# Reordering the opening loads of an attention and FFN kernel, and making the next key's scores by block

**Profile.** One profiled execution on the slowest core, in us unless ns is written; L12 is line 12 of the kernel. 1 busy time (PEld: TensorE's weight loads), 2 busy tenths in 40 slices (PEclk: granted clock), 3 DMA queues, 4 the chain that ended last, 5 costly groups with the idle time before them and its releaser, 6 DMA issues.

```text
span 960.5 us, 51108 instructions
## 1 busy us (share of the span) xinstructions
PE 858.6 (89%) x22497; PEld 686.8 (72%) x22497; DVE 740.4 (77%) x1120; ACT 746.3 (78%) x1452; POOL 411.3 (43%) x686
## 2 busy tenths in 40 slices
PE   4667999999999999999999999999999999999233
PEld 2425989798987775788977866879886856887223
DVE  3449988788988877888979868878888858874366
ACT  3524989898988888888989878889888878889221
POOL 3361862011223536983223737963125548932100
PEclk9767999999999999999999999999999999999665
DMA  9831222121221111111121111121211111210000
GB/s 231 243 95 36 60 51 60 45 60 53 58 55 51 43 50 51 38 47 53 55 63 54 54 51 29 53 54 54 64 53 53 51 31 53 51 31 15 1 1 11
DMA packets 38973, 54.34 MB, mean 57 GB/s; under 512 B 8920, under 2 KB 30360, under 8 KB 38552
## 3 DMA queue, kind: packets, MB, share of 16 engines
q1 hardware_dynamic: 35840, 48.86, 18.0%
q10 hardware_dynamic: 2912, 2.22, 1.0%
HBM read 45.02 MB, written 5.77 MB: 53 GB/s over the span
## 4 chain that ended last, share of the span: by engine, by line
PE 72%; DVE 13%; ACT 5%; issue 4%; DMA 3%; POOL 2%; SPq 1%; POOLq 0%; DVEq 0%; ACTq 0%
PE banks L785 22%; PE banks L746 20%; PE banks L697 10%; PE banks L691 10%; DVE masked_scores L987 3%; DVE mx L992 3%; ACT et L880 2%; PE banks L792 2%; PE banks L823 2%; DMA turn_sb<-turn 2%; PE banks L833 1%; PE banks L766 1%; DVE top L1008 1%; PE banks L756 1%; ACT o_raw L899 1%
## 5 line engine op out<-in xcount | busy, mean ns | idle before, releaser
L880 ACT ACTIVATE et<-banks 128x512 f32<-128x512 f32 x1088 | 635.8, 601 | 64.8 <-PE banks L746 7.2
L746 PE MATMUL banks<-qst,kst 98*32 98x384 bf16 (+3 forms) x4864 | 455.7, 348 | 2.9 <-ACT et L880 2.9
L987 DVE CUSTOM_DVE_ANT_0 masked_scores<-banks,strip 128x1024 bf16<-128x1024 f32 x272 | 332.2, 1222 | 83.6 <-PE banks L697 70.4
L785 PE MATMUL banks<-et,vst 128*32 128x128 f32 x8704 | 371.8, 272 | 11.3 <-ACT o_raw L899 11.0
L992 DVE TENSOR_REDUCE mx<-banks 128x1 f32<-128x1024 f32 x240 | 293.6, 1224 | 58.6 <-PE banks L691 32.8
L785 PEld LDWEIGHTS banks<-et,vst 128*32 128x32 f32 x8704 | 284.9, 109 | 49.0 <-ACT et L880 16.4
L746 PEld LDWEIGHTS banks<-qst,kst 98*32 98x32 bf16 x4864 | 190.9, 96 | 46.8 <-ACT et L880 17.3
L691 PE MATMUL banks<-kst,qst 96*32 96x512 bf16 (+13 forms) x2560 | 206.2, 340 | 14.8 <-DVE mx L987 7.5
L697 PE MATMUL banks<-kst,qst 96*32 96x512 bf16 (+10 forms) x2496 | 206.1, 348 | 3.2 <-DVE mx L992 2.9
L1136 POOL TENSOR_SCALAR_AFFINE_SELECT et<-et 128x512 f32<-128x512 f32 x64 | 40.8, 637 | 285.9 <-ACT et L880 285.1
L691 PEld LDWEIGHTS banks<-kst,qst 96*32 96x32 bf16 x2560 | 93.1, 97 | 38.8 <-DVE mx L987 15.4
(11 more groups left out here) (143 smaller groups left out, 849.9 us busy)
## 6 DMA issues: line engine op xcount, KB each, us to landing
kst<-parts_k SPq DMA_DIRECT2D x128, 96.0 KB
kst<-parts_k SPq DMA_DIRECT2D x128, 64.0 KB
qst<-parts_q SPq DMA_DIRECT2D x128, 48.0 KB
kst<-parts_k SPq DMA_DIRECT2D x128, 32.0 KB
qst<-parts_q SPq DMA_DIRECT2D x128, 32.0 KB
parts_q<-prt SPq DMA_DIRECT2D x21, 128.0 KB, 4.5
turn_sb<-turn SPq DMA_DIRECT2D x8, 256.0 KB, 8.5
qst<-parts_q SPq DMA_DIRECT2D x128, 16.0 KB
```

The source lines that it names most:

```text
L746: ins = pe.matmul(o[32 * g:32 * g + 32, cols], kst[0:STACK_ROWS, r, v, j], qst[0:STACK_ROWS, r, v, cols], start=(cols.start == 0), stop=(c ...
L785: ins = pe.matmul(pv_bank[32 * x:32 * x + 32, out_cols], vst[:, u % 3, jb, :], et[:, g, 128 * x:128 * x + 128], start=(p == 0), stop=(p == T),
L880: act.activation(et[:, n % ETS, :], piece(m), ACT.Exp, scale=SCALE).then_inc(piece_taken, 1)
L987: dve.tensor_tensor_reduce(out=masked_scores[:, e % SLOTS, :], in0=slot(e), in1=strip[:, at:at + 1024], scale=1.0, scalar=-3.0e38, op0=ALU ...
```

**Starting point.**

| quantity | value |
|---|---|
| time, median of 3 runs | 961.03 us (959.8 to 964.41) |
| profiled execution | 962.23 us |
| its span in the trace | 960.5 us |
| TensorE busy, share of span | 89% |
| VectorE busy | 77% |
| ScalarE busy | 78% |
| GpSimd busy | 43% |
| DMA, first two of 40 slices (24 us each) | 231 and 243 GB/s |
| DMA, third and fourth slice | 95 and 36 GB/s |

**Reference program.**

```python
Q, K, V = heads(x @ Wq), heads(x @ Wk), heads(x @ Wv)      # B, H, S, 8
r = sinusoid_rel_pos(S, 8)
scores = (Q K^T + u K^T + rel_shift(Q r^T + v r^T)) / sqrt(8)
out = softmax(scores) V                                     # all heads side by side
x = layernorm(x + out @ Wo + bo)
h = silu(fp4(x) @ fp4(w_gate)^T) * (fp4(x) @ fp4(w_up)^T)
x = layernorm(x + fp4(h) @ fp4(w_down)^T)
# rel_shift pads one column and reshapes: query q sees, for keys past q + 1,
# the scores of query q + 1; the key right after the query sees a plain zero term
```

**Modification.** The first stage gets three buffers for turn instead of two. The fixed rows of stack 0 alone are loaded in the first stage; those of stacks 1 to 3 are loaded in the second stage, each ahead of its stack. The x load by token (xb) and bo move from the first stage to the start of ScalarE's second stage, ahead of the FFN weights. In the first stage ScalarE, not SyncE, loads the query rows of unit 0 and sends the last piece of QU and RA, between its token copies; SyncE loads the key rows of unit 0 as soon as all key parts have landed. VectorE copies the odd tokens, ScalarE the even ones. z is made in four blocks of 512 queries: the first in GpSimd's and VectorE's opening, the others between the units. The addition of bo to xb on GpSimd is made in four blocks too.

```diff
-            turn = sbp("turn_sb", [128, 2, 2, 512], F32)
+            turn = sbp("turn_sb", [128, 3, 2, 512], F32)
...
-                    for r in range(STACKS):
-                        sp.dma_start(kst[TYPE_ROWS:STACK_ROWS, r, :, :], a["key_stack"]).then_inc(fixed_in, 16)
+                    load_turn(2)
+                    sp.wait_ge(turned, 2)
+                    load_turn(3)
+                    load_fixed(sp, a, 0, kst, stack_in[0])
...
-                    for n in (KK, QU, RA):
-                        sp.wait_ge(parts_out[n], 64 if n == KK else 192)
-                    load_stack(sp, part_k, part_q, 0, qst, kst, stack_in[0])
+                    sp.wait_ge(parts_out[KK], 64)
+                    load_keys(sp, part_k, 0, kst, stack_in[0])
+                    sp.wait_ge(parts_out[QU], 192)
+                    sp.wait_ge(parts_out[RA], 192)
...
                 def _(act):
-                    act.dma_start(xb[:], a["L0_attn_x"].rearrange("b (t p) c -> p (b t) c", p=128)) \
-                        .then_inc(xb_in, 16)
...
                         if c >= 1:
                             by_token(2 * c - 2)
-                            by_token(2 * c - 1)
-                    for t in range(6, T):
+
+                    act.wait_ge(parts_out[QU], 144)
+                    act.wait_ge(parts_out[RA], 144)
+                    load_queries(act, part_q, 0, qst, stack_in[0])
+                    for n in (RA, QU):
+                        act.wait_ge(lo_done[n], 4 + (n == RA))
+                        c = slice(1536, S + (n == RA))
+                        for p in range(3):
+                            act.dma_start(part_q[n, :, p, :, c], prt[:, n, p, c]).then_inc(parts_out[n], 16)
+                    for t in range(6, T, 2):
                         by_token(t)
...
                 def _(dve):
+                        if c >= 1:
+                            by_token(2 * c - 1)
+                    for t in range(7, T, 2):
+                        by_token(t)
...
-                load_stack(sp, part_k, part_q, 1, qst, kst, stack_in[1])
-                load_stack(sp, part_k, part_q, 2, qst, kst, stack_in[2])
-                shift(0)
-                load_stack(sp, part_k, part_q, 3, qst, kst, stack_in[3])
+                for u in range(1, STACKS):
+                    if u == 3:
+                        shift(0)
+                    load_fixed(sp, a, u, kst, stack_in[u])
+                    load_stack(sp, part_k, part_q, u, qst, kst, stack_in[u])
...
+                act.dma_start(xb[:], a["L0_attn_x"].rearrange("b (t p) c -> p (b t) c", p=128)).then_inc(xb_in, 16)
+                act.dma_start(borow[:], a["L0_attn_bo"].rearrange("(o c) -> o c", o=1).to_broadcast([128, C])) \
+                    .then_inc(xb_in, 16)
                 act.wait_ge(w_pad, 1)
...
-                dve.wait_ge(nat_z, 1)
-                z = mx[:, :, :, 3]
-                dve.tensor_reduce(z.rearrange("p h t -> p t h"), zprod.rearrange("p t (h d) -> p t h d", h=H),
-                                  AX.X, ALU.add).then_inc(z_sum, 1)
...
+                next_score(0)
                 max_extra(0)
...
+                        if i == 4 and u in (4, 8, 12):
+                            next_score(u // 4)
...
+                next_parts(0)
                 pool.memset(shared[:, W_COLS:2 * W_COLS], 0.0).then_inc(w_pad, 1)
```

More of the change, by code:

```diff
@@ L100, in wide, with load_keys @@
     return ap.rearrange("p (n o) -> p n o", o=1).to_broadcast([shape[0], shape[1], n])
-def load_stack(sp, part_k, part_q, u, qst, kst, loaded):
-    r, h, q0 = u % STACKS, u % H, QB * (u // H)
+def load_keys(sp, part_k, u, kst, loaded):
+    r, h = u % STACKS, u % H
     rows = slice(h * DK, h * DK + DK)
@@ L111, in load_stack, with load_queries @@
             sp.dma_start(kst[at:at + n * DK, r, v, :], src).then_inc(loaded, 16)
+def load_queries(sp, part_q, u, qst, loaded):
+    r, h, q0 = u % STACKS, u % H, QB * (u // H)
     for kind in (QU, RA):
@@ L118, in load_stack, with load_fixed @@
             sp.dma_start(qst[at:at + n * DK, r, :, :], src).then_inc(loaded, 16)
+def load_stack(sp, part_k, part_q, u, qst, kst, loaded):
+    load_keys(sp, part_k, u, kst, loaded)
+    load_queries(sp, part_q, u, qst, loaded)
+def load_fixed(sp, a, r, kst, loaded):
+    sp.dma_start(kst[TYPE_ROWS:STACK_ROWS, r, :, :], a["key_stack"]).then_inc(loaded, 16)
 def program(nc, a, out):
@@ L157, in program @@
         nat_done = sem("nat_done")
-        nat_taken = sem("nat_taken")
+        nat_taken = [sem(f"nat_taken{n}") for n in range(2)]
         turned = sem("turned")
@@ L168, in program @@
         strip_clear = sem("strip_clear")
-        fixed_in = sem("fixed_in")
         with ExitStack() as pre:
@@ L199, in load_turn @@
                                 .to_broadcast([H, DK, 512])
-                            sp.dma_start(turn[:, c % 2, n, :], src).then_inc(in_turn[c], 16)
+                            sp.dma_start(turn[:, c % 3, n, :], src).then_inc(in_turn[c], 16)
                     for c in range(4):
@@ L206, in _ @@
                             load_turn(c)
-                    for r in range(STACKS):
-                        sp.dma_start(kst[TYPE_ROWS:STACK_ROWS, r, :, :], a["key_stack"]).then_inc(fixed_in, 16)
+                    load_turn(2)
+                    sp.wait_ge(turned, 2)
+                    load_turn(3)
+                    load_fixed(sp, a, 0, kst, stack_in[0])
                     for c in range(4):
-                        if c < 2:
-                            sp.wait_ge(turned, 2 * c + 2)
-                            load_turn(c + 2)
-                        for n in (KK, QU, RA):
-                            at = slice(512 * c, 512 * c + 512 + (c == 3 and n == RA))
+                        at = slice(512 * c, 512 * c + 512)
+                        sp.wait_ge(lo_done[KK], c + 1)
+                        sp.dma_start(part_k[:, :, at].rearrange("k p s -> p k s"), prt[:, KK, :, at]) \
+                            .then_inc(parts_out[KK], 16)
+                        if c == 3:
+                            break
+                        for n in (QU, RA):
                             sp.wait_ge(lo_done[n], c + 1 + (n == RA))
[L217 to L220, removed]
                             for p in range(3):
                                 sp.dma_start(part_q[n, :, p, :, at], prt[:, n, p, at]).then_inc(parts_out[n], 16)
-                    for n in (KK, QU, RA):
-                        sp.wait_ge(parts_out[n], 64 if n == KK else 192)
-                    load_stack(sp, part_k, part_q, 0, qst, kst, stack_in[0])
+                    sp.wait_ge(parts_out[KK], 64)
+                    load_keys(sp, part_k, 0, kst, stack_in[0])
+                    sp.wait_ge(parts_out[QU], 192)
+                    sp.wait_ge(parts_out[RA], 192)
                 @block.tensor
@@ L231, in by_token @@
                         if t >= 2:
-                            pe.wait_ge(nat_taken, t - 1)
+                            pe.wait_ge(nat_taken[t % 2], t // 2)
                         both = banks[:, 6 + t % 2, :].rearrange("p (k n c) -> p k n c", k=2, n=2)
@@ L269, in _ @@
                                   .to_broadcast([128, C])).then_inc(in_rest, 16)
-                    act.dma_start(xb[:], a["L0_attn_x"].rearrange("b (t p) c -> p (b t) c", p=128)) \
-                        .then_inc(xb_in, 16)
-                    act.dma_start(borow[:], a["L0_attn_bo"].rearrange("(o c) -> o c", o=1)
-                                  .to_broadcast([128, C])).then_inc(xb_in, 16)
                     def by_token(t):
                         act.wait_ge(nat_done, t + 1)
-                        act.copy(natq[:, t, :, :].rearrange("p n c -> p (n c)"), banks[:, 6 + t % 2, 0:256])
-                        act.copy(natv[:, t, :, :].rearrange("p n c -> p (n c)"), banks[:, 6 + t % 2, 256:512]) \
-                            .then_inc(nat_taken, 1)
+                        act.copy(natq[:, t, :, :].rearrange("p n c -> p (n c)"), banks[:, 6, 0:256])
+                        act.copy(natv[:, t, :, :].rearrange("p n c -> p (n c)"), banks[:, 6, 256:512]) \
+                            .then_inc(nat_taken[0], 1)
                     for c in range(4):
@@ L299, in _, with by_token @@
                 def _(dve):
+                    def by_token(t):
+                        dve.wait_ge(nat_done, t + 1)
+                        dve.tensor_copy(natq[:, t, :, :].rearrange("p n c -> p (n c)"), banks[:, 7, 0:256])
+                        dve.tensor_copy(natv[:, t, :, :].rearrange("p n c -> p (n c)"), banks[:, 7, 256:512]) \
+                            .then_inc(nat_taken[1], 1)
                     dve.memset(prt[:, RA, :, S:S + 1], 0.0).then_inc(lo_done[RA], 1)
@@ L307, in _ @@
                         dve.wait_ge(in_turn[c], 32)
-                        dve.scalar_tensor_tensor(term[:, 0, :], q, bias[:, 1:2], turn[:, c % 2, 0, :],
```

(45 more changed lines are left out.)

**Forecast.** The prediction took unit 0's extra maximum, waiting for ScalarE's copy behind the FFN weights, as the bound: near 73 us against 73.33. With later reductions nearly hidden, the sum was about 0 to -1.5 us: 959.5 us, range 952 to 967.

**Outcome.** New time over old: 1.0104, so slower.

| | before | after |
|---|---|---|
| time, median of 5 runs | 960.54 us | 970.61 us |
| ratio, with 95% interval | 1 | 1.0104 (1.0087 to 1.0121) |
| profiled execution | 962.23 us | 971.63 us |
| its span | 960.5 us | 969.9 us |
| second stage starts (first GpSimd operation) | 55.26 us | 55.36 us |

The kernel became 1.0% slower. One of the five executions of the kernel after took 2240.86 us and counts as slow; the ratio and its interval leave it out. All but 0.3 us of the 9.4 us between the two spans is there by unit 0's extra maximum, which starts 9.12 us later.

A forecast was written before the change was run, and what follows sets the result against it.

The forecast's parts named there:

- The step that failed first: Second stage's start: estimated near 52.5 us instead of 55.26, though ScalarE's remaining token copies follow twelve issues.
- The step that failed second: FFN weights in the second stage: landing 17 to 19 us after 52.5, near 70.5, behind the x load.
- The strongest way to the other side: Second stage: x load delays FFN weights its whole 14 us, maximum near 80, 968 us; slower by over 0.5%: 0.23.
- The wait for turn: First stage: VectorE's 5.20 us idle for the third piece of turn is taken away by third buffer and later loads.
- unit 0's halves: VectorE, second stage: unit 0's eight maxima were to end near 64 us instead of 70.46.
- z: Before unit 0's extra maximum: the whole reduction and its addition, 2.87 us, shrinks to an estimated 0.6.
- activations and copy: ScalarE, after the FFN weights land: 2.2 us of activations and 0.25 of copy before the extra maximum.
- everything moves with that maximum: Rest of the kernel: everything after unit 0's extra maximum shifts with it.
- the three later z reductions: After unit 0: three reductions of 0.6 us, nearly all hidden behind TensorE.
- Unit 0's stack: Before unit 0's scores: its keys load while ScalarE still sends the last query parts; before, 5.20 us after the last issue.

**Why the prediction was wrong.**

I forecast no change (959.5 us, range 952 to 967), because the last step of unit 0's row maxima, its extra maximum, would come near 73 us, where it came before (73.33). It came at 82.45, and the kernel took 970.61 us, 1.0% more than before.

**The main cause.** VectorE can't finish unit 0's maximum without a copy that ScalarE makes only when the FFN weights have landed. The change made these weights land 24.53 us after the second stage starts instead of 14.35, and did not make that stage start sooner (55.36 us against 55.26). VectorE was through with the eight halves of unit 0 at 65.6 us, 4.9 sooner than before, and with z, the score of the next key, at 66.2, and then stood for 16.28 us for that copy. In the kernel before the copy had been ready at 72.07, 1.3 us before VectorE came to it. Two things in the opening of the second stage make the wait longer, and runs show each: the x and bo loads ahead of the weights (with these alone put back into the first stage the wait was 19.40 us; with these alone moved in the kernel before it grew from 14.35 to 21.20) and the fixed rows of the next stacks (with these alone put back, 19.26 us). With both put back the wait was 17.10 us. A third thing stands behind these two: GpSimd makes its z parts ahead of the clearing that lets the weights be issued. In the changed kernel it did not hold the weights, since the clearing was over at 58.95 us and bo's issue held ScalarE until 60.90; with both loads put back it counts, and with the clearing put first as well the wait was 13.11 us, even less than before. The savings of the two loads do not add up: 5.13 and 5.27 us alone, 7.43 together. The fixed rows are issued by SyncE and the weights by ScalarE, and still one delays the other. The Trainium skill, in "DMA: Bandwidth & Descriptors", section "Issuing engines are not separate DMA queues", says that transfers started by different engines run on the same 16 DMA engines and interleave; this case agrees, with those 5.27 us.

**The step that failed first: when the second stage starts.** I reckoned that the third turn buffer and the earlier load of unit 0's stack would outweigh twelve more issues on ScalarE, and put the start near 52.5 us; it was 55.36. Moving the x load out of the first stage does free it: with that alone done to the kernel before, the second stage began at 49.44. The rest of the change takes 5.9 us of it back. The timelines of ScalarE, TensorE and VectorE in the changed kernel show where:

```profile
35.49 0.36 ACT L288 COPY early<-banks 128x256 f32<-128x256 f32 x1
...
37.11 2.69 ACTq L123 DMA_DIRECT2D qst<-parts_q  x6
39.84 3.97 ACTq L314 DMA_DIRECT2D parts_q<-prt  x6
43.85 0.37 ACT L288 COPY early<-banks 128x256 f32<-128x256 f32 x1 [7.72 <-DMA parts_q<-prt]
...
44.55 1.22 PE L249 MATMUL banks<-w,xT_sb 128*128 128x256 f32 x2 [4.59 <-ACT natv L289]
...
54.65 0.41 DVE L323 COPY natv<-banks 128x256 f32<-128x256 f32 x1
```

ScalarE's timeline in the kernel before with only x moved:

```profile
35.47 0.36 ACT L272 COPY early<-banks 128x256 f32<-128x256 f32 x1
...
47.32 0.38 ACT L273 COPY natv<-banks 128x256 f32<-128x256 f32 x1
```

Twelve issues take 6.7 us before ScalarE's last five token copies, TensorE's token projections wait for the first of these (4.59 us idle before 44.55), and the stage ends with the last token copy, VectorE's at 55.06. The two kernels are level up to the copy of the fifth token tile (35.49 and 35.47 us); with only x moved the last copy was over at 47.70. In the changed kernel and its five variants, the second stage starts 17.6 to 18.6 us after the first of the twelve issues, which comes between 36.69 and 42.04 us. Putting these issues back on SyncE alone was not tried, so that they are the whole of the 5.9 us is read from the traces and not shown by a run. What a run shows is that with the x load and all fixed rows back in the first stage, as they were before, the second stage still began 4.3 us later (59.60 us).

**The step that failed second: the weights.** I put their landing 17 to 19 us after the stage's start, for queueing behind the x load, sharing the engines with the fixed rows and waiting for GpSimd; it was 24.53. The mechanism was the right one for the two loads; its size was not. Beyond the 14.35 us of before and 2.3 for GpSimd, my 17 to 19 us left 0.4 to 2.4 for the x load and the fixed rows together, and with both put back the wait fell by 7.43; that the issue of bo would hold ScalarE for 4.64 us I had not counted. The two misses, 2.9 us for the stage and 6.5 for the weights against the middle of what I gave, are the 9.4 us between the 73 I forecast for the maximum and its 82.45.

**The strongest way to the other side** was the x load holding up the weights for all of its 14 us, with the maximum near 80 and 968 us (my own terms, 52.5 + 14 + 14 + 2.45, add up to 83). The outcome is close to that by luck: the x and bo loads were worth 5.13 us and not 14, and the rest came from the fixed rows and from a stage that started later than forecast. I had given a slower kernel a chance of 0.23.

**What held.** The wait for turn went (5.20 us of VectorE idle before, none after); unit 0's halves ended at 65.6 where I said near 64 (10.2 us into the stage, where I had 11.5); z took 0.68 us where I said 0.6, instead of 2.87; activations and copy took 2.56 us from the weights to the maximum, against 2.45. And afterwards everything moves with that maximum: in all eight kernels measured the rest of the span is 886.2 to 889.1 us, the three later z reductions included. Unit 0's stack also came early enough: its scores began with the stage, at 55.38 us, where they had begun at 59.73 and 4.5 us after the stage. That gained nothing, since VectorE came sooner to a copy that came later. The next wait was close behind: stack 1, the key and query rows of unit 1, whose fixed rows now load in the second stage too, let TensorE begin unit 1's scores only at 76.09 us (69.47 before), after 11.59 us of waiting. With the weights 14.35 us after the stage's start, as before, and this stack no sooner, VectorE would have waited there next. TensorE's timeline of the changed kernel:

```profile
76.09 0.30 PE L723 MATMUL banks<-kst,qst 96*32 96x32 bf16 x4 [11.59 <-DMA qst<-parts_q]
```

**What to carry to other kernels.**

When a transfer is moved out of a crowded stretch, look at what is issued behind it and beside it in the new one, on every queue, and which of these the next stage waits for: here neither the x load nor the fixed rows were needed before the FFN weights, and each cost these weights, on which everything waited, 5 us. ScalarE made no copies while it issued transfers, so the 6.7 us of twelve issues stood ahead of copies that TensorE waited for. And a stage whose first work starts sooner is worth nothing while a second wait a few microseconds behind it stays: find the next wait in line, and move that too.

**What the runs showed of the hardware.**

The issue of one small load can hold the engine for long behind a load of many short rows: bo, 64 KB, took 4.64 us to issue right behind x (2048 rows of 512 bytes), 2.26 with the fixed rows out of the stretch, and 12.56 when x came right behind the weights, where other loads of 64 KB took about 0.45.

The last weight landed late while the DMA engines were on average far from busy. The windows of the kernel after (window, us, busy time of PE, PEld, DVE, ACT, POOL, granted clock, DMA share, GB/s):

```profile
65.00:70.00 5.00, 0.00 (x0) 0.00 (x0) 1.17 (x2) 0.00 (x0) 0.00 (x0) 0.50 0.78 189
70.00:75.00 5.00, 0.00 (x0) 0.00 (x0) 0.00 (x0) 0.00 (x0) 0.00 (x0) 0.50 0.38 93
75.00:80.00 5.00, 1.90 (x20) 0.57 (x20) 0.00 (x0) 0.11 (x1) 0.00 (x0) 0.50 0.17 61
```

The share is 0.78, 0.38 and 0.17 in the 15 us up to the landing. That would fit a part of the 16 engines still having work while the others had none. The Trainium skill, in "DMA: Bandwidth & Descriptors", section "Why a DMA increments its semaphore by 16 and not by 1", says that a transfer issued by SyncE or ScalarE uses the largest number of engines up to 16 that divides the slowest dimension on both sides, and the lowest-numbered ones. By that page an estimate is that the fixed rows, 50 partitions, use ten engines and the key rows, copied three and two times, only three and two. No run here shows which engines were busy.

TensorE's granted clock was 0.50 of full speed, its 1.2 GHz level, in the stretch where it waited for the token copies (idle 4.13 us before its matmuls at 36.19 and 4.59 before those at 44.55), and back at full speed, 2.4 GHz, from 50 us. The windows of the kernel after:

```profile
36.00:44.00 8.00, 3.78 (x8) 2.52 (x8) 1.76 (x5) 0.28 (x2) 1.29 (x1) 0.50 0.56 159
44.00:50.00 6.00, 5.45 (x16) 4.34 (x16) 0.76 (x2) 1.66 (x6) 0.00 (x0) 0.61 0.26 84
50.00:55.00 5.00, 4.27 (x18) 2.71 (x16) 2.21 (x6) 1.43 (x5) 0.00 (x0) 1.00 0.00 0
```

A pair of its token matmuls took 1.06 us at 46.42 and 0.59 at 51.69, so that the token work after the wait also ran at the lower rate at first.
